# A graph layer on one core: gathers of edge ends held back until an earlier gather has landed

**Profiler page.** The page is one execution under the profiler, slowest core; times in us unless marked ns, Lnnn a source line. Parts: engine busy times, 40 slices in busy tenths (PEclk is TensorE's granted clock), DMA queues, the critical chain, the costliest instruction groups (busy, mean ns, idle before and its releaser), DMA issues.

```text
span 883.6 us, 18308 instructions
## 1 busy us (share of the span) xinstructions
PE 725.5 (82%) x3154; PEld 426.7 (48%) x3155; DVE 678.5 (77%) x2304; ACT 627.6 (71%) x1434; POOL 534.3 (60%) x740
## 2 busy tenths in 40 slices
PE   0168878877888798888788888888999999999897
PEld 0034434433344443344443434444477878777765
DVE  3275877757768778777787777778779999898886
ACT  0247767756677777767777767768688889888885
POOL 7736666664756666666666666662067766665553
PEclk9999998998999999999999999999999999999999
DMA  6415655554555556565556555554567999999998
GB/s 153 104 60 183 202 177 201 193 168 153 169 187 182 198 193 217 169 190 193 188 192 217 192 170 190 186 197 151 198 212 214 293 330 344 348 351 347 351 348 305
DMA packets 102924, 190.34 MB, mean 215 GB/s; under 512 B 15481, under 2 KB 16892, under 8 KB 102896
## 3 DMA queue, kind: packets, MB, share of 16 engines
q1 hardware_dynamic: 49824, 87.46, 29.4%
q10 hardware_dynamic: 40528, 76.89, 24.1%
q0 software_dynamic: 12544, 25.72, 11.4%
HBM read 110.13 MB, written 79.87 MB: 215 GB/s over the span
## 4 chain that ended last, share of the span: by engine, by line
PE 24%; ACT 20%; issue 18%; DVE 15%; another core or an unknown queue 9%; ACTq 6%; DMA 4%; DVEq 2%; POOLq 1%; POOL 1%; SPq 0%
ACT zn L596 6%; PE bank L985 4%; PE bank L1019 4%; DVE xg L519 3%; PE bank L986 3%; PE bank L725 2%; PE bank L709 2%; DVE bn L454 2%; PE bank L756 2%; ACT m2t L623 2%; ACT ht L603 2%; PE bank L718 2%; DVE bn L445 2%; ACT dist L946 2%
## 5 line engine op out<-in xcount | busy, mean ns | idle before, releaser
L368 POOL DMA_INDIRECT xg<-x_in,hu_i x392 | 387.8, 989 | 213.7 <-remote 63.6
L853 POOL TENSOR_TENSOR low<-msgs,high 128x128 fp32r<-128x128 f32 x259 | 128.6, 509 | 107.7 <-ACT high L937 104.7
L596 ACT ACTIVATE zn<-xn,shift,rstd 128x128 f32<-128x128 f32 x392 | 160.2, 482 | 6.2 <-DVE rstd L492 4.6
L725 PE MATMUL bank<-ht,w_uh 128*128 128x512 f32 x196 | 112.0, 654 | 62.5 <-ACT ht L615 42.0
L985 PE MATMUL bank<-hot,low 128*128 128x512 f32 x259 | 116.8, 451 | 10.5 <-POOL low L853 3.8
L883 DVE TENSOR_SCALAR hot<-node,dst_f,minus_base 128x512 fp32r<-128x512 f32 x185 | 103.9, 598 | 11.4 <-issue 5.6
L1019 PEld LDWEIGHTS bank<-w_out,u_t 128*128 128x128 f32 x784 | 99.3, 191 | 13.8 <-issue 6.1
L519 DVE TENSOR_SCALAR xg<-xg,rstd,shift 128x128 f32<-128x128 f32 x392 | 105.7, 348 | 0.1
L1019 PE MATMUL bank<-w_out,u_t 128*128 128x128 f32 x784 | 105.0, 277 | 0.2 <-ACT u_t L970 0.2
L986 PE MATMUL bank<-hot,high 128*128 128x512 f32 x259 | 103.0, 398 | 0.0
L615 ACT ACTIVATE ht<-bank,b_u 128x512 f32<-128x512 f32 x98 | 67.2, 686 | 44.5 <-remote 23.1
(11 more groups left out here) (89 smaller groups left out, 1216.4 us busy)
## 6 DMA issues: line engine op xcount, KB each, us to landing
hu_i<-hu_scratch SPq DMA_DIRECT2D x98, 256.0 KB, 4.4
xh_i<-xh_scratch SPq DMA_DIRECT2D x98, 256.0 KB, 4.5
out<-xh_o SPq DMA_DIRECT2D x97, 256.0 KB, 4.4
hu_scratch<-ht ACTq DMA_DIRECT2D x48, 512.0 KB
xh_scratch<-xh_o ACTq DMA_DIRECT2D x48, 512.0 KB
xn<-x_in ACTq DMA_DIRECT2D x44, 512.0 KB
xg<-x_in,hu_i POOLq DMA_INDIRECT x392, 4.0
edge<-edge_t_in ACTq DMA_DIRECT2D x45, 64.0 KB
```

Of the source, the lines that this page charges most:

```text
L368: pool.indirect_dma_start(xg[:, slot, t, :], None, x, bass.IndirectOffsetOnAxis(ap=ends_all[:, s, t:t + 1], axis=0), engine_sem=s_made).th ...
L596: ins = act.activation(zn[:, slot % 2, t - 8, :], xn[:, slot, t - 8, :], ACT.Relu, bias=shift[:, slot % 2, t:t + 1], scale=rstd[:, slot % ...
L725: pe.matmul(p_hu[:], w_uh[:], ht[:, slot % 2, 2 + n, :], start=True, stop=True).then_inc(s_hus, 1)
L853: return pool.tensor_tensor(low[:, at, :], msgs[:, k, :], high[:, at, :].bitcast(F32), ALU.subtract)
```

**Old kernel.**

- timed runs, median of 3: 791.87 us (789.97 to 792.49)
- profiled execution, span: 883.6 us
- its own time beside the span: none is recorded with the profile
- busy, share of the span: PE 82%, DVE 77%, ACT 71%, POOL 60%, weight loads 48%
- GpSimd's gather instructions: 392, 387.8 us busy, 213.7 us idle just before them
- DMA in 100 to 600 us: mean 188 GB/s
- DMA in 660 to 883 us: busy share 0.95, 324 GB/s
- queue of the gathers: 25.72 MB in 12544 packets, 11.4% of the 16 engines

**Reference program.**

```python
h = maximum(layernorm(x), 0)
msg_input = concatenate([h[src], h[dst], edge_attr])     # 25000 x (128 + 128 + 32)
m = relu(msg_input @ Wm1 + bm1)
messages = relu(m @ Wm2 + bm2)
agg = segment_sum(messages, dst, num_segments=N)         # 50000 x 128
u = relu(concatenate([h, agg]) @ Wu1 + bu1)
out = x + h + (u @ Wu2 + bu2)
```

**Change tried.** Each of the 32 places gets a semaphore of its own, which counts the landings in it. `s_made`, `s_last` and the four slot semaphores go. Gather n waits until gather n - 3 has landed (`AHEAD` stays 3); VectorE waits before each tile's statistics for that tile's own semaphore.

```diff
-        s_xg = [sem(f"ends_gathered{i}") for i in range(4)]
-        s_last = [sem(f"last_ends_gathered{t}") for t in range(8)]
-        s_made = sem("gathers_issued")
+        s_xg = [[sem(f"ends_gathered{i}_{t}") for t in range(8)] for i in range(4)]
...
-                    sp.wait_ge(s_last[t], 16)
+                    sp.wait_ge(s_xg[(STEPS - 1) % 4][t], 16 * ((STEPS - 1) // 4 + 1))
...
                         if n >= AHEAD:
-                            pool.wait_ge(s_made, n - AHEAD + 1)
+                            of, nth = (n - AHEAD) // 8, (n - AHEAD) % 8
+                            pool.wait_ge(s_xg[of % 4][nth], 16 * (of // 4) + 16)
                         pool.indirect_dma_start(
                             xg[:, slot, t, :], None, x,
-                            bass.IndirectOffsetOnAxis(ap=ends_all[:, s, t:t + 1], axis=0), engine_sem=s_made
-                            ).then_inc(s_xg[slot] if s < STEPS - 1 else s_last[t], 16)
+                            bass.IndirectOffsetOnAxis(ap=ends_all[:, s, t:t + 1], axis=0)
+                            ).then_inc(s_xg[slot][t], 16)
...
-                    if below(s, STEPS - 1):
-                        dve.wait_ge(s_xg[slot], 128 * use + 128)
                     for t in range(8):
-                        if not below(s, STEPS - 1):
-                            dve.wait_ge(s_last[t], 16)
+                        dve.wait_ge(s_xg[slot][t], 16 * use + 16)
                         ins = dve.bn_stats(bn[:, (slot + 1) % 2, t, :], xg[:, slot, t, :])
                     ins.then_inc(s_stat, 1)
```

**After the run.** Change in run time: +6.9%.

| | us, median | ratio to before, 95% interval |
|---|---|---|
| before | 791.30 (789.97 to 792.49) | |
| changed | 846.16 (843.15 to 849.12) | 1.0688 [1.0661, 1.0715] |

The change costs 55 us. The profiled execution of the changed kernel took 844.94 us (span 843.2), as long as the timed ones. The profile of before, 883.6 us long, had been stretched, and why isn't known. The profiler as such doesn't lengthen an execution here: four further profiles, of kernels that run in 788 to 805 us, span 785.8 to 802.8 us.

A forecast was written before the change was run, and what follows sets the result against it. Prediction: stage one, paced by TensorE, VectorE and ScalarE in turn, becomes paced by gathers, three per landing time. Some 45 steps x 1.2 us = 54 us, less a 16 us lead, adds 38 us: 830 us, range 791 to 870 us.

The forecast's parts named there:

- That gathers would become the pace, through three in one landing time: Stage one: at most three gathers in flight per landing time, so gathers, not TensorE, VectorE and ScalarE, set the step.
- That eight waits a step on VectorE cost nothing: Stage one: the eight waits ahead of VectorE's statistics add no time, as no idle time shows in the last step.
- Room in the kernel before: Stage one, before the change: gathers have 1.7 us to spare in a 12.06 us step, 0.2 us each.
- count of 45 steps: Stage one: some 45 steps each lose 1.2 us to the slower gathers, 54 us in all.
- Interval of 1.5 us: GpSimd in stage one: time between gathers becomes 4.5 / 3 = 1.5 us, 12.0 us for eight.
- the way to no loss: Stage one: landing nearer 3.5 us, interval 1.27 us, below the step's 1.35; time stays 792 us; chance within 0.3%: 0.24.
- A lead of 16 us to spend: End of stage one: the last gather lands 16 us before VectorE takes it up, which offsets that much loss.
- Sum: Whole kernel: 54 us of slower steps less the 16 us lead gives 38 us of loss, so 830 us.
- Stage two untouched: Stage two, after stage one's gathers and statistics: the change doesn't touch it.

**Why the direction and the range held, and which terms were mis-sized.**

The main cause: a gather is held until the third before it has landed, and three in flight are too few for the landings that come slowly while ScalarE's queue moves its stores and loads. Two kernels show it. In one the old gate is put back and the new semaphores stay, so that a gather waits only until the descriptors of the third before it are written: it took 788.43 us. In the other four gathers may be in flight instead of three: it took 788.51 us. The changed kernel took 846.16 us. The mean interval between gathers rises from 1.299 us ((511.6 - 3.6) / 391, with the old gate put back) to 1.493 us ((587.3 - 3.5) / 391), over 391 intervals 75.8 us. In the changed kernel 107 gathers start more than 0.35 us after the one before has ended, in all 74 us beyond the plain gap of 0.30 us, so holds are nearly the whole of it.

- **That gathers would become the pace, through three in one landing time: right.** The changed kernel's chain that ended last is 43% gathers in flight, and VectorE waits 93.9 us for them; with the old gate it waits for none.
- **That eight waits a step on VectorE cost nothing: right.** With them and the old gate the kernel is as fast as before.
- **Room in the kernel before: mis-sized, the term that missed most.** The prediction read 1.7 us a step to spare from a 1.97 us gap put down to an unknown releaser, took it for a wait on TensorE's slot, and shrank the stretched profile's 12.06 us step evenly to 10.8 us, or 1.35 us a gather. (Its 8 x 1.25 + 1.7 is 11.7 us, not the 12.06 us that it was said to fill.) With the old gate put back, unstretched, that gap isn't there: gathers go out back to back, 1.299 us on average, 10.4 us for eight, and VectorE takes up a step every 10.5 us ((520.13 - 131.57) / 37, from the statistics of the 11th step to those of the 48th). That leaves 0.1 us a step. The stretch wasn't even either: up to the end of the last statistics of gathered ends the profile of before took 625.7 us against 531.7 us with the old gate put back, and after it 257.9 us against 254.1 us. So nearly every hold shows, but for the lead below. The 391 intervals give up 75.8 us, where the prediction had 54 us; about 5 us of the difference is its count of 45 steps, as 391 intervals are nearly 49.
- **Interval of 1.5 us: the number held (1.493) by luck, as its reason didn't.** It was taken as 4.5 / 3, a landing of 4.0 us, read from one gather, plus 0.2 us of traffic and 0.3 us to issue. The mean landing is 3.34 us, and (3.34 + 0.3) / 3 = 1.21 us would bind nothing, being under the 1.25 us that a gather takes anyway. Its spread binds: a tenth land within 2.49 us, a tenth take over 4.28 us, and 167 of 392 are over 3.45 us, beyond which the third gather after is late (three intervals of 1.25 us less the 0.3 us of issue). A quick landing doesn't make up for a slow one, as no two gathers of this trace start less than 1.24 us apart. A landing taken too long and a spread left out offset one another. So the way to no loss that the prediction named, a landing nearer 3.5 us, did not hold either: the mean was below that, and the time still rose.
- **A lead of 16 us to spend: right.** From the start of the last gather to the end of the last statistics there are 20.1 us with the old gate (511.6 to 531.7) and 3.4 us in the changed kernel (587.3 to 590.7): 16.7 us spent.
- **Sum.** 75.8 - 16.7 = 59.1 us up to the end of those statistics; the spans, from the old gate put back to the changed kernel, differ by 843.2 - 785.8 = 57.4 us. The prediction's 54 - 16 = 38 us gave 830 us against 846.16 measured, within its range of 791 to 870 us; of the 55 us between the timed kernels that is 0.7.
- **Stage two untouched: right.** From the end of the last statistics of gathered ends to the end of the span there are 252.5 us (843.2 - 590.7), with the old gate 254.1 us (785.8 - 531.7).

Why landings are slow: in the changed kernel, for gathers between 100 and 560 us, in the stretch from 1 to 4 us after a gather's start, ScalarE's queue (q10) keeps the DMA engines 0.59 busy where the landing takes over 3.45 us, and 0.17 where it takes under 2.7 us. With stage one's stores to scratch memory cut to 16 of 128 partitions the landings over 3.45 us drop from 167 to 75, and the time with the changed kernel's gate to 805.01 us, against 791.10 us for the kernel before with the same small stores: 13.9 us of the 55 us are left. On this the Trainium skill, "DMA: Bandwidth & Descriptors", section "SWDGE vs HWDGE vs iDMA", states that software- and hardware-generated transfers feed different queues inside each DMA engine, which the engine serves in turn; the trace agrees in that a gather lands later where the other queue's share is larger. What makes the other 75 landings slow was not tried, nor whether a store delays a landing in the DMA engines or at the memory.

Left open: with the old gate put back, and with four in flight, the kernel is 0.2% to 0.3% faster than before (0.9978 [0.9964, 0.9991] and 0.9969 [0.9955, 0.9983]). Both have the semaphore for each place; why that gains was not tried.

**What to carry to other kernels.**

Where the engine that issues transfers has hardly any time to spare, a bound on transfers in flight is to be sized by the slow landings, not by the mean: the depth must cover landing time over issue interval for nearly all of them, or each late one holds back an engine that can't catch up. Here GpSimd had 0.1 us a step to spare, 167 landings were later than three gathers allow and 18 later than four, and that one step was worth 7% of the time. Before the spare time of an engine is read from a profile, its span is to be set beside the timed runs; if it is stretched, small gaps by unknown releasers are no measure of room.

**What the runs showed of the hardware.**

A gather of 64 KB keeps GpSimd 0.95 us in the median, but lands 2.4 to 7.0 us after its start (the kernel with the old gate), so the instruction's end says nothing of the data. The Trainium skill, "Perfetto Trace Analysis", section "DMA Instruction — SWDGE (GPSIMD)", states that the profiler ends such an instruction when its descriptors are written, not when the data has moved; the trace agrees, 0.95 us against 2.4 us for the quickest landing.

When a held gather of the changed kernel is released, it starts 0.26 us after the landing in the median (0.76 us at the 90th percentile), so mostly no later than the 0.30 us between two gathers that wait for nothing. One piece of the changed kernel's chain, in order of time (start us, us, what), shows a slow landing and the next release:

```profile
243.91 4.18 DMA xg<-x_in,hu_i
248.10 0.26 issue
248.35 0.94 POOL xg L367
249.30 0.31 issue
249.60 5.39 DMA xg<-x_in,hu_i
```

The landing of 4.18 us holds the gather at 248.35 us, the third after it; the next one in the chain takes 5.39 us to land.
